# Cross attention on one core: a pair of score banks shifted by matmul, two single banks shifted by ScalarE's bias

## The chip, the cores and the metric

The kernel runs on one core of one Trainium2 chip. The time is in device microseconds of that core, from start to end of one execution; the profile's span runs from its first to its last instruction and is a little shorter.

## The reference

A small perceiver: two layers over `x` (2 x 128 rows of 128 features) with a context `ctx_1024` (2 x 2048 rows). Each layer is a cross attention, a self attention and a feed-forward part. The change is in the second layer's cross attention, whose softmax runs over the queries (`axis=1`), not over the keys:

```python
q = (queries @ Wq + bq).reshape(N, L, H, D)      # N = 2, L = 128, H = 16 heads, D = 8
k = (keys @ Wk + bk).reshape(N, S, H, D)         # S = 2048
v = (values @ Wv + bv).reshape(N, S, H, D)
sm = jnp.einsum('nlhd,nshd->nlhs', q, k) / math.sqrt(D)
sm = jax.nn.softmax(sm, axis=1)
attn = jnp.einsum('nlhs,nshd->nlhd', sm, v).reshape(N, L, H * D)
return attn @ Wo + bo
```

## The kernel before

Everything is written out by hand, one program for each engine, joined by semaphores; each engine runs its own list strictly in order. In the cross attention the 2 x 2048 keys are cut into `TILES` = 32 tiles of 128. In a tile the keys lie on the 128 partitions, so that the softmax over queries is a reduction along a row. The 16 heads are four groups g of four heads (`G`, `GH`); a group's scores are one matmul of 512 columns (4 heads x 128 queries) into one PSUM bank.

Group number k = 4 t + g counts groups over all tiles, and group k uses bank k % 6 (`SBANKS`). For each group, in this order: TensorE computes the scores (`scores`, L1260). VectorE takes the maximum of each of the four heads, a 128 x 4 result from 128 x 512 (`maxima`, L892, tile `mD`). TensorE subtracts it with a second matmul into the same bank, minus the identity times the maxima repeated over the queries (`shift`, L1267). ScalarE exponentiates with the scale 1/sqrt(8) as a constant. For even k this is one instruction over 512 columns (`exps`, L671); for odd k it is one instruction of 128 columns for each head, each followed by a read of ScalarE's accumulator, which gives the sum (`exps_heads`, L680, tile `z`). ScalarE goes through half tiles (`UNITS` = 64) of one even and one odd group.

The sums of the even groups are made elsewhere: GpSimd folds the exponentials twice (`half` L515, `quart` L522) and VectorE sums what is left (`sums`, L897). VectorE takes the reciprocal of all 16 sums of a tile (`sums_reciprocal`, L910), GpSimd scales the values by it (`scale_values`, L508), and TensorE multiplies them with the exponentials into one bank for the batch (`apply`, L1279, three tiles later, `ALAG`). The exponentials of four tiles are kept (`TSLOTS`). TensorE issues scores three groups ahead of the shifts (`AHEAD`).

Ahead of the stage, queries are built from `PS` and the bias column `vcol` (L882) and spread over head groups (L876, L650). After it, `heads_out(b)` on VectorE masks the heads (L917) and `project_heads(b)` on TensorE projects them (L1287). The names arena (exponentials), big (values, before that keys and queries of the self attention), PS (PSUM), vs (scaled values) and quart are tiles. Elsewhere, ScalarE instructions whose bias is a column of a tile show it as an operand, as in `PS,vcol` or `PS,nmax`.

## Time and profile before

| | |
|---|---|
| median of 3 runs | 233.88 us (231.83 to 234.68) |
| the profiled execution | 231.84 us, span 230.0 us |
| granted TensorE clock | 1.00 of 2.4 GHz |
| TensorE busy | 216.9 us (94%) |
| VectorE busy | 168.9 us (73%) |
| ScalarE busy | 154.4 us (67%) |
| GpSimd busy | 106.0 us (46%) |

Busy time is the union of an engine's instructions. The instructions of an engine overlap by a little, and matmuls by more, so the distance from start to start is what one costs when they follow each other, and the duration is the time until its result is there. The stage of the change lies in the middle of the span.

### The profile page before, as it was taken

What the parts mean: (1) busy time and instruction counts of PE and PEld (TensorE: products, weight loads), DVE (VectorE), ACT (ScalarE), POOL (GpSimd) and SP (SyncE); (2) the same over time, 40 slices, a digit from 0 to 9 for tenths busy, and PEclk for the clock granted to TensorE, in tenths of its full rate; (3) what the DMA queues carried; (4) which work ended last, traced back from release to release, by engine and by line L of the source; (5) the groups of instructions that cost most, each with busy time, mean ns of one, the idle gap of its engine ahead of it and who ended that gap; (6) DMA issues with size and microseconds to landing.
All of it is one profiled execution on the core that took longest, in us unless ns stands there. A gap on an engine that the chain in (4) does not pass through costs nothing.

```text
span 230.0 us, 5226 instructions
## 1 busy us (share of the span) xinstructions
PE 216.9 (94%) x1692; PEld 145.1 (63%) x1692; DVE 168.9 (73%) x382; ACT 154.4 (67%) x679; POOL 106.0 (46%) x162
## 2 busy tenths in 40 slices
PE   5998898999997899999999999999998899999995
PEld 5865874474885445555555555555545469769994
DVE  2284665756648999999999999999985466466664
ACT  2246228537667999999999999999990155152331
POOL 4799015401120668777778777778761250200000
PEclk9999999999999999999999999999999999999999
DMA  6845007944910145497778433330000000000000
GB/s 183 296 90 108 0 0 205 235 117 121 287 50 6 34 113 140 111 214 148 190 133 254 115 93 94 93 93 3 1 1 3 0 3 3 0 0 3 0 0 23
DMA packets 36056, 20.47 MB, mean 89 GB/s; under 512 B 4761, under 2 KB 35134, under 8 KB 35902
## 3 DMA queue, kind: packets, MB, share of 16 engines
q1 hardware_dynamic: 35886, 20.08, 33.7%
q8 instruction: 13, 0.21, 0.4%
q14 instruction: 13, 0.11, 0.2%
q10 hardware_dynamic: 144, 0.07, 0.1%
HBM read 15.55 MB, written 4.33 MB: 86 GB/s over the span
## 4 chain that ended last, share of the span: by engine, by line
PE 68%; POOL 10%; issue 8%; DVE 6%; ACT 6%; DMA 1%; POOLq 0%; DVEq 0%; ACTq 0%
PE PS L1267 15%; PE PS L1279 14%; PE PS L1260 11%; PE PS L1398 3%; PE PS L1399 3%; PE PS L1077 3%; PE PS L1413 3%; ACT arena L680 3%; PE PS L1037 3%; POOL spread_r L465 2%; PE PS L1333 2%; PE PS L1176 2%; POOL vm L482 1%; ACT arena L671 1%; POOL minus_head L452 1%
## 5 line engine op out<-in xcount | busy, mean ns | idle before, releaser
L892 DVE TENSOR_REDUCE mD<-PS 128x4 fp32r<-128x512 f32 x128 | 82.7, 670 | 3.0 <-PE PS L1260 1.0
L680 ACT ACTIVATE arena<-PS 128x128 f32<-128x128 f32 x256 | 71.7, 357 | 0.0
L680 ACT ACTIVATION_READ_ACCUMULATOR arena<-PS 128x1 f32 x256 | 64.6, 290 | 0.0
L1267 PE MATMUL PS<-mD,minus_r 128*128 128x512 f32 x128 | 54.6, 428 | 0.3 <-DVE mD L892 0.3
L1260 PE MATMUL PS<-qst,kst 128*128 128x512 f32 x128 | 51.3, 402 | 2.5 <-DVE qst L876 1.2
L515 POOL TENSOR_TENSOR half<-arena 128x512 f32<-128x512 f32 x31 | 39.5, 1275 | 13.0 <-ACT arena L671 13.0
L671 ACT ACTIVATE arena<-PS 128x512 f32<-128x512 f32 x64 | 42.4, 662 | 0.0
L1267 PEld LDWEIGHTS PS<-mD,minus_r 128*128 128x128 f32 x128 | 24.0, 187 | 22.9 <-DVE mD L892 20.8
L1279 PE MATMUL PS<-arena,vs 128*32 128x256 f32 x512 | 33.8, 385 | 0.0
L1260 PEld LDWEIGHTS PS<-qst,kst 128*128 128x128 f32 x128 | 24.0, 188 | 8.6 <-ACT arena L680 3.4
L508 POOL TENSOR_TENSOR vs<-big,rz 128x128 f32<-128x128 f32 x32 | 13.0, 406 | 23.1 <-DVE rz L910 23.1
L1279 PEld LDWEIGHTS PS<-arena,vs 128*32 128x32 f32 x512 | 13.6, 109 | 15.8 <-POOL vs L508 9.6
L422 POOL TENSOR_TENSOR rstd<-mv,mhalf 128x2 f32<-128x2 f32 x6 | 4.2, 702 | 41.2 <-DVE mv L755 41.2
L522 POOL TENSOR_TENSOR quart<-half 128x256 f32<-128x256 f32 x31 | 22.7, 732 | 0.1
L720 ACT ACTIVATE arena<-PS,vcol 128x256 f32<-128x256 f32 (+1 forms) x17 | 7.9, 473 | 14.0 <-PE PS L1399 14.0
L897 DVE TENSOR_REDUCE z<-quart 128x8 f32<-128x256 f32 x31 | 13.0, 420 | 2.8 <-POOL quart L522 0.7
L982 DVE SCALAR_TENSOR_TENSOR arena<-PS,vcol,arena 128x256 f32<-128x256 f32 (+1 forms) x17 | 8.2, 483 | 8.2 <-ACT arena L720 8.2
L539 ACT COPY xnT<-PS 128x256 f32<-128x256 f32 x5 | 1.9, 373 | 13.6 <-PE PS L1308 8.2
L1398 PE MATMUL PS<-xnT,cxT 128*128 128x256 f32 x32 | 9.8, 387 | 0.0
L1413 PE MATMUL PS<-wd,arena 128*128 128x128 f32 x64 | 9.5, 276 | 0.1
L1399 PE MATMUL PS<-xnT,cxT 128*128 128x256 f32 x32 | 9.5, 379 | 0.0
L570 ACT COPY cxT<-PS 128x512 f32<-128x512 f32 x4 | 2.3, 586 | 10.6 <-PE PS L1044 10.6
(228 smaller groups left out, 356.5 us busy)
## 6 DMA issues: line engine op xcount, KB each, us to landing
kst<-kscr SPq DMA_DIRECT2D x64, 128.0 KB, 2.7
kscr<-khi SPq DMA_DIRECT2D x8, 256.0 KB, 3.5
kscr<-arena SPq DMA_DIRECT2D x8, 256.0 KB, 3.5
cx<-in_ctx_dram SPq DMA_DIRECT2D x2, 512.0 KB, 4.9
cx<-in_ctx_dram SPq DMA_DIRECT2D x1, 1024.0 KB, 7.4
wxq<-in_L_xattn_Wq_dram SPq DMA_DIRECT2D x4, 64.0 KB, 4.1
qst<-qsel SPq DMA_DIRECT2D x16, 16.0 KB
w<-in_L_attn_qkv_w_dram SPq DMA_DIRECT2D x1, 192.0 KB, 2.8
```

The costliest lines, as they stand in the source:

```text
L508: nc.gpsimd.tensor_tensor(vs[:, t % TSLOTS, :, :].rearrange("p g (h d) -> p (g h) d", h=GH), vx[:, t // NT, t % NT, :].rearrange("p (h d) ...
L515: nc.gpsimd.tensor_tensor(half[:, t % 2, :, :, :], ex[:, t % TSLOTS, 0:G:2, :, 0:T // 2], ex[:, t % TSLOTS, 0:G:2, :, T // 2:T], ALU.add). ...
L522: nc.gpsimd.tensor_tensor(quart[:, t % TSLOTS, :, :, :], half[:, t % 2, :, :, 0:T // 4], half[:, t % 2, :, :, T // 4:T // 2], ALU.add).the ...
L671: nc.scalar.activation(ex[:, t % TSLOTS, k % G, :, :].rearrange("p h t -> p (h t)"), PS[:, k % SBANKS, :], ACT.Exp, scale=SCALE).then_inc( ...
L680: last = nc.scalar.activation(ex[:, t % TSLOTS, k % G, h, :], PS[:, k % SBANKS, T * h:T * h + T], ACT.Exp, scale=SCALE, accum_out=z[:, t % ...
L892: v.tensor_reduce(mD[:, k % MSLOTS, :], PS[:, k % SBANKS, :].rearrange("p (h t) -> p h t", h=GH), AX.X, ALU.max).then_inc(d_max_ready, 1)
L1260: mm(PS[:, k % SBANKS, :], kst[:, t // 2 % KPAIRS, G * (t % 2) + g, :], qst[:, t // NT, g, :, :].rearrange("p h t -> p (h t)"), start=True ...
L1267: mm(PS[:, k % SBANKS, :], minus_r[:, :], mD[:, k % MSLOTS, :, None].broadcast_to([128, GH, T]), start=False, stop=True, skip_group_check= ...
L1279: last = mm(PS[32 * g:32 * g + 32, 6 + t // NT, 2 * T * part:2 * T * part + 2 * T], vs[:, t % TSLOTS, g, :], ex[:, t % TSLOTS, g, 2 * part ...
L1398: mm(PS[0:rows, 2 * (n % 3), 0:B * T], lg_, xf, start=True, stop=True)
L1399: mm(PS[0:rows, 2 * (n % 3), B * T:2 * B * T], lu, xf, start=True, stop=True).then_inc(f_gate_up_ready, 1)
L1413: last = mm(PS[:, 6 + b, 0:D], hh[:, n % 3, T * b:T * b + T] if n else hh[0:I, 0, T * b:T * b + T], wd[:, n - 1, :] if n else wds[:, :], s ...
```

## The change

Of the four groups of a tile, groups 2 and 3 become a pair and groups 0 and 1 become singles. The pair has two adjacent banks, 2 and 3 for even tiles, 4 and 5 for odd ones. It gets one maximum over 1024 columns (`pair_max`), two shift matmuls behind one wait (`shift`), and one exponential over 1024 columns (`pair_exps`). Its sums are folded as those of the even groups were. A single always uses its own bank, 0 or 1. Its maximum is written negated (`single_max`, tile `msingle`), no matmul shifts it, and the four exponentials of its heads take the negated maximum as their bias (`single_exps`). Since the bias is added after the scale, the scale 1/sqrt(8) moves into the queries: into the copy of the transposed queries, and into a new bias column `vcol_q`, made by one VectorE instruction much earlier. On GpSimd `scale_values` moves behind the second fold. The sums of tile 30 move ahead of `heads_out(0)`. The last tile takes its pair first.

ScalarE over the first tiles of the stage, before. L557 is the last copy of values.

```order
L557 COPY big<-PS 128x512 x2
L671 ACTIVATE arena<-PS 128x512
L680 ACTIVATE arena,z<-PS 128x128 x4
L671 ACTIVATE arena<-PS 128x512
L680 ACTIVATE arena,z<-PS 128x128 x4
```

The same place in the changed kernel:

```order
L560 COPY big<-PS 128x512 x2
L684 ACTIVATE arena,z<-PS,msingle 128x128 x8
L675 ACTIVATE arena<-PS 128x1024
L684 ACTIVATE arena,z<-PS,msingle 128x128 x8
L675 ACTIVATE arena<-PS 128x1024
```

A tile was twice one wide and four head instructions; it is now eight head instructions, each with `msingle` as a further operand, and one of double width.

TensorE in the middle of the stage, one tile before:

```order
L1279 MATMUL PS<-arena,vs 32x256 x7
L1267 MATMUL PS<-mD,minus_r 128x512 [waits d_max_ready]
L1260 MATMUL PS<-qst,kst 128x512 [waits d_exp_sums_ready]
L1267 MATMUL PS<-mD,minus_r 128x512 [waits d_max_ready]
L1260 MATMUL PS<-qst,kst 128x512 [waits d_exp_ready,d_keys_loaded0]
L1267 MATMUL PS<-mD,minus_r 128x512 [waits d_max_ready]
L1260 MATMUL PS<-qst,kst 128x512 [waits d_exp_sums_ready]
L1267 MATMUL PS<-mD,minus_r 128x512 [waits d_max_ready]
L1260 MATMUL PS<-qst,kst 128x512 [waits d_exp_ready]
L1279 MATMUL PS<-arena,vs 32x256 [waits d_vscaled_ready]
```

and one tile of the changed kernel:

```order
L1263 MATMUL PS<-qst,kst 128x512 [waits d_exp_sums_ready]
L1263 MATMUL PS<-qst,kst 128x512 [waits d_exp_ready]
L1263 MATMUL PS<-qst,kst 128x512
L1290 MATMUL PS<-mpair,minus_r 128x512 [waits d_pair_max]
L1290 MATMUL PS<-mpair,minus_r 128x512
L1263 MATMUL PS<-qst,kst 128x512 [waits d_exp_sums_ready]
L1303 MATMUL PS<-arena,vs 32x256 [waits d_vscaled_ready]
L1303 MATMUL PS<-arena,vs 32x256 x7
```

Shifts and scores no longer alternate. The next pair's scores stand ahead of this pair's shifts, group 0's scores behind them, and the value matmuls between the scores of group 0 and of group 1.

VectorE in the middle of the stage, before:

```order
L897 TENSOR_REDUCE z<-quart 128x2x4 [waits d_quarters_ready]
L892 TENSOR_REDUCE mD<-PS 128x4 [waits d_shifted_ready,d_scores_ready] x2
L910 RECIPROCAL rz<-z 128x16 [waits d_vscaled_ready,d_exp_sums_ready,d_sums_ready]
L892 TENSOR_REDUCE mD<-PS 128x4 [waits d_shifted_ready,d_scores_ready] x2
L897 TENSOR_REDUCE z<-quart 128x2x4 [waits d_quarters_ready]
```

and in the changed kernel:

```order
L898 TENSOR_REDUCE mpair<-PS 128x8 [waits d_pair_scored]
L903 TENSOR_REDUCE msingle<-PS 128x4 [waits d_single_scored]
L908 TENSOR_REDUCE z<-quart 128x8 [waits d_quarters_ready]
L903 TENSOR_REDUCE msingle<-PS 128x4 [waits d_single_scored]
L919 RECIPROCAL rz<-z 128x16 [waits d_vscaled_ready,d_exp_sums_ready,d_sums_ready]
```

Four maxima a tile have become three, the first of double size, and the sums stand between the maxima of the two singles.

```diff
-        mD = sb("mD", [128, MSLOTS, GH], F32R)
+        mpair = sb("mpair", [128, 2, 2, GH], F32R)
+        msingle = sb("msingle", [128, 2, GH])
+        vcol_q = sb("vcol_q", [128, G])
...
+        def d_pair_banks(t):
+            return slice(2 + 2 * (t % 2), 4 + 2 * (t % 2))
...
-                    sp.wait_ge(d_scores_ready, 2 * G * (n - KPAIRS) + 2 * G)
+                    sp.wait_ge(d_pair_scored, 2 * (n - KPAIRS) + 2)
+                    sp.wait_ge(d_single_scored, 4 * (n - KPAIRS) + 4)
...
             for t in range(TILES - 1):
-                gp.wait_ge(d_exp_ready, 2 * t + 2)
-                nc.gpsimd.tensor_tensor(half[:, t % 2, :, :, :], ex[:, t % TSLOTS, 0:G:2, :, 0:T // 2],
-                                        ex[:, t % TSLOTS, 0:G:2, :, T // 2:T], ALU.add).then_inc(d_halves_ready, 1)
-                if t >= 1:
-                    scale_values(t - 1)
+                gp.wait_ge(d_exp_ready, t + 1)
+                nc.gpsimd.tensor_tensor(half[:, t % 2, :, :, :], ex[:, t % TSLOTS, 2:G, :, 0:T // 2],
+                                        ex[:, t % TSLOTS, 2:G, :, T // 2:T], ALU.add).then_inc(d_halves_ready, 1)
                 gp.wait_ge(d_halves_ready, t + 1)
                 if t >= TSLOTS:
                     gp.wait_ge(d_sums_ready, t - TSLOTS + 1)
                 nc.gpsimd.tensor_tensor(quart[:, t % TSLOTS, :, :, :], half[:, t % 2, :, :, 0:T // 4],
                                         half[:, t % 2, :, :, T // 4:T // 2], ALU.add).then_inc(d_quarters_ready, 1)
+                if t >= 1:
+                    scale_values(t - 1)
...
-            xnT_copy(2)
+            act.wait_ge(xnT_psum_ready, 3)
+            nc.scalar.activation(xnT[:, :, :], PS[:, 7, 0:B * T].rearrange("p (b t) -> p b t", b=B), ACT.Copy,
+                                 scale=SCALE).then_inc(xnT_ready, 1)
...
-            def exps(u):
-                t, k = u // 2, 2 * u
-                act.wait_ge(d_shifted_ready, k + 1)
+            def pair_exps(t):
+                act.wait_ge(d_shifted_ready, t + 1)
                 if t >= TSLOTS:
                     act.wait_ge(d_applied, t - TSLOTS + 1)
                     act.wait_ge(d_quarters_ready, t - TSLOTS + 1)
-                nc.scalar.activation(ex[:, t % TSLOTS, k % G, :, :].rearrange("p h t -> p (h t)"), PS[:, k % SBANKS, :],
-                                     ACT.Exp, scale=SCALE).then_inc(d_exp_ready, 1)
-
-            def exps_heads(u):
-                t, k = u // 2, 2 * u + 1
-                act.wait_ge(d_shifted_ready, k + 1)
+                nc.scalar.activation(ex[:, t % TSLOTS, 2:G, :, :].rearrange("p g h t -> p (g h t)"),
+                                     PS[:, d_pair_banks(t), :].rearrange("p a s -> p (a s)"), ACT.Exp).then_inc(d_exp_ready, 1)
+
+            def single_exps(t, g):
+                act.wait_ge(d_single_max, 2 * t + g + 1)
                 if t >= TSLOTS:
+                    act.wait_ge(d_applied, t - TSLOTS + 1)
                     act.wait_ge(d_rsums_ready, t - TSLOTS + 1)
                 for h in range(GH):
-                    last = nc.scalar.activation(ex[:, t % TSLOTS, k % G, h, :], PS[:, k % SBANKS, T * h:T * h + T],
-                                                ACT.Exp, scale=SCALE,
-                                                accum_out=z[:, t % TSLOTS, k % G, h:h + 1])
+                    last = nc.scalar.activation(ex[:, t % TSLOTS, g, h, :], PS[:, g, T * h:T * h + T], ACT.Exp,
+                                                bias=msingle[:, g, h:h + 1], accum_out=z[:, t % TSLOTS, g, h:h + 1])
                 last.then_inc(d_exp_sums_ready, 1)
 
-            for u in range(UNITS):
-                exps(u)
-                exps_heads(u)
+            for t in range(TILES):
+                if t == TILES - 1:
+                    pair_exps(t)
+                single_exps(t, 0)
+                single_exps(t, 1)
+                if t < TILES - 1:
+                    pair_exps(t)
...
+            link(v.tensor_scalar(vcol_q[:, :], vcol[:, V_XQ:V_XQ + G], SCALE, None, ALU.mult))
...
-                                           vcol[:, V_XQ + g:V_XQ + g + 1],
+                                           vcol_q[:, g:g + 1],
...
-            def maxima(k):
-                dve.wait_ge(d_scores_ready, k + 1)
-                if k >= MSLOTS:
-                    dve.wait_ge(d_shifted_ready, k - MSLOTS + 1)
-                v.tensor_reduce(mD[:, k % MSLOTS, :], PS[:, k % SBANKS, :].rearrange("p (h t) -> p h t", h=GH),
-                                AX.X, ALU.max).then_inc(d_max_ready, 1)
+            def pair_max(t):
+                dve.wait_ge(d_pair_scored, t + 1)
+                v.tensor_reduce(mpair[:, t % 2, :, :], PS[:, d_pair_banks(t), :].rearrange("p a (h t) -> p a h t", h=GH),
+                                AX.X, ALU.max).then_inc(d_pair_max, 1)
+
+            def single_max(t, g):
+                dve.wait_ge(d_single_scored, 2 * t + g + 1)
+                v.tensor_reduce(msingle[:, g, :], PS[:, g, :].rearrange("p (h t) -> p h t", h=GH),
+                                AX.X, ALU.max, negate=True).then_inc(d_single_max, 1)
...
             def last_sums(t):
-                for n in range(2):
-                    dve.wait_ge(d_exp_ready, 2 * t + n + 1)
-                    last = v.tensor_reduce(z[:, t % TSLOTS, 2 * n, :], ex[:, t % TSLOTS, 2 * n, :, :], AX.X, ALU.add)
-                last.then_inc(d_sums_ready, 1)
+                dve.wait_ge(d_exp_ready, t + 1)
+                v.tensor_reduce(z[:, t % TSLOTS, 2:G, :], ex[:, t % TSLOTS, 2:G, :, :], AX.X, ALU.add).then_inc(d_sums_ready, 1)
...
-            for u in range(UNITS):
-                t = (u - SLAG) // 2
-                if u >= SLAG and u % 2 == SLAG % 2:
-                    sums(t)
-                for k in (2 * u, 2 * u + 1):
-                    maxima(k)
-                if u >= SLAG and u % 2 == SLAG % 2:
-                    sums_reciprocal(t)
+            single_max(0, 0)
+            single_max(0, 1)
+            pair_max(0)
+            for t in range(TILES):
+                if t + 1 < TILES:
+                    pair_max(t + 1)
+                    single_max(t + 1, 0)
+                if t >= 1:
+                    sums(t - 1)
+                if t + 1 < TILES:
+                    single_max(t + 1, 1)
+                if t >= 1:
+                    sums_reciprocal(t - 1)
             heads_out(0)
-            sums(TILES - 2)
-            sums_reciprocal(TILES - 2)
             last_sums(TILES - 1)
             sums_reciprocal(TILES - 1)
...
-            def scores(k):
-                t, g = k // G, k % G
-                if k < G:
+            def scores(t, g, bank):
+                if t == 0:
                     pe.wait_ge(d_queries_dve_ready, 2 * (g // 2 + 1))
                     pe.wait_ge(d_queries_act_ready, 2 * (g // 2 + 1))
                     pe.wait_ge(d_q_parts_ready, g + 1)
-                if k == G:
+                return mm(PS[:, bank, :], kst[:, t // 2 % KPAIRS, G * (t % 2) + g, :],
+                          qst[:, t // NT, g, :, :].rearrange("p h t -> p (h t)"),
+                          start=True, stop=(g < 2), skip_group_check=True)
+
+            def pair_scores(t):
+                if t == 1:
                     pe.wait_ge(v_rows_ready, 6)
                 if t == NT:
                     pe.wait_ge(d_queries_spread, 16 * 16)
-                if k % (2 * G) == 0:
+                if t % 2 == 0:
                     pe.wait_ge(d_keys_loaded[t // 2 % KPAIRS], 64 * (t // 2 // KPAIRS + 1))
-                if k >= SBANKS:
-                    pe.wait_ge(d_exp_sums_ready if k % 2 else d_exp_ready, (k - SBANKS) // 2 + 1)
-                mm(PS[:, k % SBANKS, :], kst[:, t // 2 % KPAIRS, G * (t % 2) + g, :],
-                   qst[:, t // NT, g, :, :].rearrange("p h t -> p (h t)"),
-                   start=True, stop=False, skip_group_check=True).then_inc(d_scores_ready, 1)
-
-            def shift(k):
-
-                pe.wait_ge(d_max_ready, k + 1)
-                mm(PS[:, k % SBANKS, :], minus_r[:, :], mD[:, k % MSLOTS, :, None].broadcast_to([128, GH, T]),
-                   start=False, stop=True, skip_group_check=True).then_inc(d_shifted_ready, 1)
+                if t >= 2:
+                    pe.wait_ge(d_exp_ready, t - 1)
+                scores(t, 2, 2 + 2 * (t % 2))
+                scores(t, 3, 3 + 2 * (t % 2)).then_inc(d_pair_scored, 1)
+
+            def single_scores(t, g):
+                if t == 0:
+                    pe.wait_ge(d_keys_loaded[0], 64)
+                else:
+                    pe.wait_ge(d_exp_sums_ready, 2 * (t - 1) + g + 1)
+                scores(t, g, g).then_inc(d_single_scored, 1)
+
+            def shift(t):
+
+                pe.wait_ge(d_pair_max, t + 1)
+                for n in range(2):
+                    last = mm(PS[:, 2 + 2 * (t % 2) + n, :], minus_r[:, :], mpair[:, t % 2, n, :, None].broadcast_to([128, GH, T]),
+                              start=False, stop=True, skip_group_check=True)
+                last.then_inc(d_shifted_ready, 1)
...
-            for k in range(AHEAD):
-                scores(k)
+            single_scores(0, 0)
+            single_scores(0, 1)
+            pair_scores(0)
             values(7)
-            for k in range(2 * UNITS):
-                shift(k)
-                if k + AHEAD < 2 * UNITS:
-                    scores(k + AHEAD)
-                if k % 4 == 3 and k // 4 >= ALAG:
-                    apply(k // 4 - ALAG)
+            for t in range(TILES):
+                if t + 1 < TILES:
+                    pair_scores(t + 1)
+                shift(t)
+                if t + 1 < TILES:
+                    single_scores(t + 1, 0)
+                if t >= ALAG:
+                    apply(t - ALAG)
+                if t + 1 < TILES:
+                    single_scores(t + 1, 1)
             project_heads(0)
...
```

## Rows read from the trace of the kernel before

**Rows 1.** The timeline of ScalarE, start and tenth half tile: start us, duration us, engine, line.

```profile
73.29 0.60 ACT L671 ACTIVATE arena<-PS 128x512 f32<-128x512 f32 x1
...
86.60 0.98 ACT L671 ACTIVATE arena<-PS 128x512 f32<-128x512 f32 x1
```

**Rows 2.** Busy us of each engine in two stretches, then the granted clock.

```profile
144.00:156.00 12.00, 12.00 (x92) 6.79 (x88) 11.52 (x24) 12.00 (x70) 8.74 (x12) 1.00 0.31 89
...
70.00:71.00 1.00, 0.00 (x0) 0.00 (x0) 0.96 (x4) 0.92 (x4) 0.00 (x0) 1.00 0.00 0
```

**Rows 3.** The timeline of VectorE, first maxima and one tile mid-stage.

```profile
70.70 1.88 DVE L892 TENSOR_REDUCE mD<-PS 128x4 fp32r<-128x512 f32 x3
...
77.97 0.68 DVE L892 TENSOR_REDUCE mD<-PS 128x4 fp32r<-128x512 f32 x1
...
137.60 0.42 DVE L897 TENSOR_REDUCE z<-quart 128x8 f32<-128x256 f32 x1
137.94 1.44 DVE L892 TENSOR_REDUCE mD<-PS 128x4 fp32r<-128x512 f32 x2
139.29 0.24 DVE L910 RECIPROCAL rz<-z 128x16 f32<-128x16 f32 x1
139.45 1.22 DVE L892 TENSOR_REDUCE mD<-PS 128x4 fp32r<-128x512 f32 x2
140.74 0.42 DVE L897 TENSOR_REDUCE z<-quart 128x8 f32<-128x256 f32 x1
```

**Rows 4.** The timeline of TensorE in the same tile.

```profile
138.25 0.39 PE L1260 MATMUL PS<-qst,kst 128*128 128x512 f32 x1
...
139.15 0.39 PE L1260 MATMUL PS<-qst,kst 128*128 128x512 f32 x1
...
140.07 1.07 PE L1279 MATMUL PS<-arena,vs 128*32 128x256 f32 x16
```

**Rows 5.** The timeline of ScalarE in the same tile.

```profile
138.95 0.27 ACT L680 ACTIVATE arena<-PS 128x128 f32<-128x128 f32 x1
139.10 0.20 ACT L680 ACTIVATION_READ_ACCUMULATOR arena<-PS 128x1 f32 x1
139.20 0.28 ACT L680 ACTIVATE arena<-PS 128x128 f32<-128x128 f32 x1
...
139.95 0.62 ACT L671 ACTIVATE arena<-PS 128x512 f32<-128x512 f32 x1
140.43 0.32 ACT L680 ACTIVATE arena<-PS 128x128 f32<-128x128 f32 x1
```

**Rows 6.** ScalarE's groups of one form: busy us, mean ns, idle before.

```profile
L704 ACT ACTIVATE qt<-PS,norm_eps 128x128 f32<-128x128 f32 x2 | 0.7, 368 | 1.0 <-PE PS L1176 1.0
...
L614 ACT CAST mT<-PS 128x128 fp32r<-128x128 f32 x1 | 0.3, 266 | 0.6 <-PE PS L1129 0.6
```

**Rows 7.** The timeline of ScalarE, instructions with and without a bias tile.

```profile
15.99 1.97 ACT L574 ACTIVATE arena<-PS,nmax 128x2048 f32<-128x2048 f32 x1
17.86 0.20 ACT L574 ACTIVATION_READ_ACCUMULATOR arena<-PS,nmax 128x1 f32 x1
...
43.99 2.06 ACT L618 ACTIVATE arena<-PS 128x512 f32<-128x512 f32 x4 [1.21 <-PE PS L1136]
...
54.38 0.68 ACT L552 ACTIVATE arena<-PS,vcol 128x512 fp32r<-128x512 f32 x1
54.95 0.69 ACT L545 ACTIVATE khi<-PS,vcol 128x512 fp32r<-128x512 f32 x1
```

**Rows 8.** The timeline at the end of the stage.

```profile
172.75 0.27 ACT L680 ACTIVATION_READ_ACCUMULATOR arena<-PS 128x1 f32 x1
172.78 1.21 DVE L902 TENSOR_REDUCE z<-arena 128x4 f32<-128x512 f32 x2
...
176.22 0.69 DVE L917 TENSOR_TENSOR otmp<-PS,mask 128x512 f32<-128x512 f32 x1 [1.94 <-PE PS L1279]
```

**Rows 9.** TensorE's weight loads for the scores fed by L837 (key spreads).

```profile
38.06 0.34 PEld L1120 LDWEIGHTS PS<-big,q0T 32*128 32x128 f32 x8 [0.94 <-ACT q0T L602]
```

15 lines of the change are left out of this document (6 added, 9 removed).

## The prediction

> **What bounds the kernel now.** I read the slices of the page first, then the stage they point at. The cross-attention stage runs from the first exponential at 73.29 us [rows 1] to the last sum read at 172.75 + 0.27 = 173.02 us [rows 8]: 99.7 us for 32 tiles, 3.117 us a tile, over two fifths of the span. In its middle TensorE and ScalarE are busy all the time, VectorE 96%, GpSimd 73%, at a granted clock of 1.00 [rows 2], so shares do not tell who sets the pace. The timeline of one tile does.
>
> VectorE repeats every 140.74 - 137.60 = 3.14 us [rows 3]. One 512-wide maximum takes 0.60 us start to start when nothing holds it ((1.88 - 0.68) / 2 in the run of three at 70.70 us). Four of them, 0.34 for the sums and 0.16 for the reciprocal make 2.90. TensorE: score and shift matmuls start (139.15 - 138.25) / 4 = 0.225 us apart; eight of them and 1.07 of value matmuls make 2.87 [rows 4]. ScalarE: an exponential over 512 columns occupies 140.43 - 139.95 = 0.48 us before the next instruction starts, a head (128 columns and the read of its accumulator) 139.20 - 138.95 = 0.25 [rows 5]. That is 2 x 0.48 + 8 x 0.25 = 2.96. ScalarE is slower than this, though: in the first nine half tiles, where it never waits, the same exponential grows from 0.60 to 0.98 us [rows 1], so completions lag behind the starts. They come every ((86.60 + 0.98) - (73.29 + 0.60)) / 9 = 1.521 us, or 3.04 us a tile. **ScalarE bounds the stage**, within 0.1 us, and the ring of score, maximum, shift and exponential adds the last 0.1. Whatever makes ScalarE slower reaches the end in full; whatever makes the others faster is worth at most that 0.1.
>
> **The change part by part.**
>
> *Shift matmuls, 128 to 64.* TensorE loses 2 x 0.225 = 0.45 us a tile: 6 x 0.225 + 1.07 = 2.42. It was not the bound; worth nothing by itself.
>
> *Maxima.* Two of four become one over 1024 columns. Bounds: no more than two of today's, 1.20, and one plus 512 bare columns. A sum over 512 columns lasts 0.65 us (two in a run take 1.21 and overlap by the 0.08 seen above, [rows 8]) and one over 256 lasts 0.42 [rows 3], so a column is (0.65 - 0.42) / 256 = 0.9 ns and the low end 0.60 + 0.46 = 1.06. I take 1.13. VectorE then needs 1.13 + 2 x 0.60 + 0.34 + 0.16 = 2.83. Hidden under ScalarE.
>
> *One exponential over 1024 columns for two over 512.* The cost of a column from a 2048-wide and a 512-wide ScalarE instruction with a bias tile is (1.97 - 0.68) / 1536 = 0.84 ns [rows 7]. So it occupies 0.48 + 512 x 0.84 ns = 0.91 us, against 2 x 0.48 = 0.96: a gain of 0.05 a tile.
>
> *The bias.* The eight head exponentials of a tile keep their number and size but now take `bias=msingle[...]`, a column in SBUF, where they had constants only. No head with a bias is in this trace; its neighbours bracket it. (a) Alone on the engine, 128 columns with the bias `norm_eps` last 368 ns, without a pointer 266 [rows 6]: +0.10. (b) Back to back, 512 columns with the bias `vcol` start 54.95 - 54.38 = 0.57 us apart, four without one (2.06 - 0.60) / 3 = 0.487 apart [rows 7]: +0.083, so it is not hidden behind the instruction before. (c) With an accumulator: 2048 columns with the bias `nmax` hand over to their accumulator read after 17.86 - 15.99 = 1.87 us, which is 1.72 of columns and 0.15; a head does so after 139.10 - 138.95 = 0.15, which is 0.107 of columns and 0.05 [rows 5, 7]: +0.10. I take 0.09, near (b), the only back-to-back one, and keep 0.083 and 0.104 as ends. Eight a tile make 0.72 us.
>
> The Trainium skill (ScalarE: Activation LUTs, section What ACT_TABLE_LOAD costs) says that each operand given as a pointer to a [128,1] column adds about 93 ns to an ACTIVATE. By that figure alone the eight would add 0.74 us a tile; the rows agree, and they decide. It is the rule that speaks against this change, since it counts instructions and not columns.
>
> *ScalarE's tile then.* By starts: 8 x (0.25 + 0.09) + 0.91 = 3.63. By completions (a half tile of 1.521 is 0.487 and four heads of 0.2585): 8 x 0.3485 + 0.487 + 0.43 = 3.70. I take 3.67. Ends: 8 x 0.333 + 0.91 = 3.57, and 8 x 0.3625 + 0.917 = 3.82.
>
> *Do the others keep up at 3.67?* Banks 0 and 1 have one buffer each, so head group 0 of the next tile is scored only when ScalarE has read this one. From there ScalarE has group 1 (1.38) and the pair (0.91) to do, 2.3 us. Meanwhile: 0.1 for the signal, 0.4 from score to VectorE, 0.7 for the maximum, 0.1 for the signal, 1.3 us; VectorE may still be at the pair's maximum, which began as soon as the last pair was exponentiated, and adds 0.1. That leaves 0.9 us. Group 1 stands behind the value matmuls on TensorE (1.07) and then has 1.1 us to spare. The new wait of a head group on `d_applied` is met by those same value matmuls, over some 0.8 us before it. GpSimd was 73% busy of 3.14 a tile [rows 2], 2.29, and has the same instructions; `scale_values` behind the quarters is read three tiles later. The loads of keys now wait for both kinds of score, but still run about four tiles ahead. SP's queue holds nothing urgent behind them. All hidden, so the stage costs 32 x (3.67 - 3.117) = +17.7 us. If this cover were gone, the price is the second rival's.
>
> *Start.* ScalarE is held by its value copies until 73.29 whatever comes first, and group 0's maximum can be taken at 70.70 [rows 3] as now: 0.
>
> *End.* Before, 176.22 - 173.02 = 3.20 us lie between the last sum and the last masking of heads, most of it three tiles of value matmuls. Now `heads_out(0)` stands behind `sums(30)`, and the 1.2 us of `last_sums` [rows 8] still follow it, so the last reciprocal and the three value products come a little later: +0.4, ends 0 and +1.
>
> *Elsewhere.* `vcol_q` is one linked VectorE instruction of four columns ahead of the key spreads, some 0.3 us as an estimate from the 0.24 of the equally small reciprocal [rows 3]. The matmuls fed by the spreads sat idle for 0.94 us until 38.06, and what came last was ScalarE's q0T [rows 9]: hidden; without that cover +0.3. The scale in the queries' transpose copy is a constant, 0.
>
> **Sum:** +17.7 + 0.4 = +18.1 us. The profiled execution took 231.84 us, 1.84 around its span of 230.0: 231.84 + 18.1 = 249.9. The median shown is 233.88, and by it the sum is 252.0; three runs spread over 2.85 us, about as much as 1 to 2%, below which a measurement of this kernel hardly tells a change. I forecast 250.5. Its own ends: 32 x (3.57 - 3.117) + 0 = +14.5 on 231.84 gives 246.3, 32 x (3.82 - 3.117) + 1.3 = +23.8 on 233.88 gives 257.7.
>
> **The rivals.**
>
> *The bias costs nothing in this place.* Its fetch could run while the accumulator of the head before is read, 0.10 us of each head [rows 5]. Against it: (c) pays it ahead of its own read, and (b) pays it with a neighbour queued. Then ScalarE needs 8 x 0.2585 + 0.917 = 2.985, VectorE 2.83, and with up to the 0.1 of the ring the tile takes 2.99 to 3.09: 32 x (3.117 - 3.04) = 2.5 us less, 229 to 231 us: not slower, and over 2% faster only if the ring's 0.1 goes too and the lag of completions with it (2.91 a tile: 225). It decides at (3.04 - 2.985) / 8 = 0.007 us a head: only below that does ScalarE gain. Chance 0.09. Half hidden (0.045), the tile takes 3.35 and the time is about 240: 0.07.
>
> *The single banks add waits.* TensorE's order puts group 0's scores behind the shift, and the shift behind the next pair's scores, which wait for ScalarE. If VectorE or TensorE come late by more than the 0.9 us of slack, ScalarE idles each tile. Today's ring costs 0.1 a tile with six banks in turn; 0.3 a tile would give 250 + 9.6 = 260. For it: fewer buffers per group. Against: VectorE has 0.84 us a tile of spare, TensorE 1.25. Chance 0.06.
>
> *TensorE's clock falls* because it now waits a third of the time. Here it stood still for the whole of 70 to 71 us at a granted clock of 1.00 [rows 2], longer than any single wait to come. At the lower level of 1.2 GHz its tile would double to 4.84 and bound the stage: 32 x (4.84 - 3.117) = +55, 287 us. The Trainium skill (TensorE: Matmul & The Clock Gate, section Why this matters for your kernels) warns of idle gaps between bursts of matmuls; the trace here shows none that cost the clock. Chance 0.02.
>
> **How the numbers follow.** Bias paid in full 0.76, half 0.07, hidden 0.09, added waits 0.06, clock 0.02. The first one's own range, 246 to 258, holds about nine tenths of its cases. To reach 0.8 I go down to 243, for a cheaper bias in part, and stop at 257.5. Slower by over 2%: 0.76 + 0.06 + 0.06 + 0.02, less a little, 0.88; within 2%: 0.09; faster: 0.03.
>
> **What would show it.** After: heads with `msingle` about 0.34 us start to start, 0.25 of it up to the accumulator read; pair exponentials 1024 wide, about 1.03 us long; tile period 3.6 to 3.8; no waits named at ScalarE; VectorE and TensorE with waits on ScalarE of 0.8 and 1.2 us a tile, where they had almost none; granted clock 1.00. I am wrong if heads follow each other by 0.25 to 0.28, or if ScalarE idles between the pair and group 0.

## The result, and the profile after

| | before | after |
|---|---|---|
| median | 234.28 us (4 runs, 231.83 to 234.77) | 254.44 us (4 runs, 252.58 to 255.21) |
| the profiled execution | 231.84 us, span 230.0 us | 254.80 us, span 253.1 us |
| mean granted TensorE clock | 1.00 | 0.978 |

The ratio is 1.0897, with an interval of 1.0832 to 1.0963: the change costs 9%.

The page of the changed kernel: busy times, the granted clock in the slices, and ScalarE's two groups of exponentials in the stage.

```profile
PE 216.6 (86%) x1628; PEld 138.4 (55%) x1628; DVE 169.4 (67%) x350; ACT 173.4 (69%) x647; POOL 107.1 (42%) x162
...
PEclk9998899999997999999999999999998899999999
...
L684 ACT ACTIVATE arena<-PS,msingle 128x128 f32<-128x128 f32 x256 | 103.8, 813 | 0.0
...
L675 ACT ACTIVATE arena<-PS 128x1024 f32<-128x1024 f32 x32 | 47.9, 1497 | 0.1
```

ScalarE is 19 us busier than the 154.4 of before, the other three within 1.1 us of what they were. It hardly waits in the stage (the last column is the idle time before an instruction, 0.1 us in all) and carries the largest share of the chain that ended last, 40%. The 813 ns of a head must not be read as its price: instructions overlap here by up to three. The timeline gives the price by the distance of starts. ScalarE, two places of the stage (start, duration, engine, line):

```profile
75.29 0.37 ACT L684 ACTIVATE arena<-PS,msingle 128x128 f32<-128x128 f32 x1
...
78.04 1.07 ACT L675 ACTIVATE arena<-PS 128x1024 f32<-128x1024 f32 x1
78.94 0.43 ACT L684 ACTIVATE arena<-PS,msingle 128x128 f32<-128x128 f32 x1
...
137.73 0.90 ACT L684 ACTIVATE arena<-PS,msingle 128x128 f32<-128x128 f32 x1
...
138.09 0.89 ACT L684 ACTIVATE arena<-PS,msingle 128x128 f32<-128x128 f32 x1
138.34 0.73 ACT L684 ACTIVATION_READ_ACCUMULATOR arena<-PS,msingle 128x1 f32 x1
138.43 0.90 ACT L684 ACTIVATE arena<-PS,msingle 128x128 f32<-128x128 f32 x1
...
140.49 1.59 ACT L675 ACTIVATE arena<-PS 128x1024 f32<-128x1024 f32 x1
141.44 0.89 ACT L684 ACTIVATE arena<-PS,msingle 128x128 f32<-128x128 f32 x1
...
193.93 0.25 ACT L684 ACTIVATION_READ_ACCUMULATOR arena<-PS,msingle 128x1 f32 x1
```

A head starts 0.34 to 0.36 us after the one before it (138.43 - 138.09 = 0.34), where it was 0.25 [rows 5]. The addition sits ahead of the accumulator read: 0.25 us to it, where it was 0.15; from the read to the next head it is 0.09, where it was 0.10. The pair takes 0.90 at first and 0.95 in the middle. A tile is 141.44 - 137.73 = 3.71 us.

The waits of the stage, and the busy us of twelve of its microseconds (PE, PEld, DVE, ACT, POOL, then the clock):

```profile
PEld PS L1263 <- ACT arena L684: 34.1, 61, 1.6
DVE msingle L903 <- PE PS L1263: 13.4, 31, 1.0
...
DVE mpair L898 <- PE PS L1263: 9.3, 30, 0.7
```

```profile
134.00:146.00 12.00, 9.64 (x68) 4.52 (x68) 9.58 (x16) 12.00 (x57) 7.24 (x10) 1.00 0.48 133
```

Everyone waits for scores, and the scores wait for ScalarE to have read their bank. VectorE and TensorE, busy 96% and 100% in [rows 2], stand at 80%.

**Where the 23.1 us of span went.**

| part of the span | before | after | difference | forecast |
|---|---|---|---|---|
| up to the first exponential | 73.29 | 75.29 | +2.0 | 0 |
| the stage, first exponential to last sum | 99.7 | 118.9 | +19.2 | +17.7 |
| last sum to last masking of heads | 3.20 | 5.13 | +1.9 | +0.4 |
| the rest | 53.8 | 53.8 | 0 | 0 |

The table compares two profiles. In that of before, the fastest of its four executions, the clock never fell; in that of the changed kernel it did. The medians differ by less, 254.44 - 234.28 = 20.2 us.

The second row is the change. From the first group 0 at 75.29 to that of tile 30 at 185.89 there are 30 tiles, 3.687 us each. Another 0.8 us lie in the last tile, whose pair now comes first. Its chain, where it leaves ScalarE and comes back:

```profile
188.47 1.00 PE PS L1303 x16
189.47 0.43 PE PS L1263
189.90 0.45 PE PS L1290 x2
...
190.37 0.04 ACT arena L675
```

The pair exponential before had started at 188.65 and would have let the next in some 0.9 us later, at 189.55. It starts at 190.37, since its shift (L1290) stood behind a set of value matmuls (L1303) and a score.

The first and third rows are mostly TensorE's clock. In the changed kernel it fell three times: from 23 to 28 us, from 78 to 82, and from 194 to 198. The second fall cost nothing: the pairs around it start at 78.04, 81.68 and 85.32, 3.64 apart. A stretch of each of the other two, with TensorE's row just ahead of the first:

```profile
23.63 2.08 PE L1089 MATMUL PS<-cx,arena 128*128 128x128 f32 x8 [2.29 <-DVE arena L823]
```

```profile
24.00:26.00 2.00, 2.00 (x11) 2.00 (x11) 0.18 (x1) 0.00 (x0) 0.00 (x0) 0.50 0.00 0
...
195.00:196.00 1.00, 1.00 (x10) 0.41 (x13) 0.08 (x1) 0.00 (x0) 0.41 (x1) 0.50 0.00 0
```

The timeline around the last one:

```profile
192.42 0.42 DVE L908 TENSOR_REDUCE z<-quart 128x8 f32<-128x256 f32 x1 [1.63 <-POOL quart L523]
...
193.05 0.63 DVE L926 TENSOR_TENSOR otmp<-PS,mask 128x512 f32<-128x512 f32 x1
...
193.73 1.57 PE L1311 MATMUL PS<-wxo,otmp 128*128 128x128 f32 x8 [2.40 <-DVE otmp L926]
...
195.23 4.00 PE L1303 MATMUL PS<-arena,vs 128*32 128x256 f32 x48
...
199.31 0.69 DVE L926 TENSOR_TENSOR otmp<-PS,mask 128x512 f32<-128x512 f32 x1 [4.22 <-PE PS L1303]
```

TensorE stood still for 2.40 us until 193.73. It waited for VectorE to mask batch 0's heads (L926 at 193.05), and the changed order puts that behind the sums of tile 30 (L908), which wait for GpSimd to fold that tile's pair. Before, the masking stood ahead of those sums, and TensorE had no gap over 0.3 us there. VectorE before:

```profile
170.87 0.63 DVE L917 TENSOR_TENSOR otmp<-PS,mask 128x512 f32<-128x512 f32 x1
...
172.16 0.42 DVE L897 TENSOR_REDUCE z<-quart 128x8 f32<-128x256 f32 x1 [0.66 <-POOL quart L522]
```

Soon after the gap the granted clock is 0.50, the level of 1.2 GHz, and the three tiles of value matmuls that end the stage take 4.00 us.

The early fall lies in the first layer, whose instructions the change does not touch, behind a gap of 2.29 us. It is 1.7 of the +2.0: without it, in the profile of experiment 5, the same stage begins at 73.61. The other 0.3 is the change's, since ScalarE's last copy of values, just ahead of the stage, now waits 1.65 us for TensorE instead of 1.26, behind one more score matmul.

### The profile page after: what moved, and what is told of

It reads as the page before. It is cut to its first block, busy times and chain, and to the rows that moved or that the text cites. A ratio compares the mean times of both kernels' runs of the same rounds, so it can differ in the third digit from the quotient of the medians.

```text
span 253.1 us, 4893 instructions
## 1 busy us (share of the span) xinstructions
PE 216.6 (86%) x1628; PEld 138.4 (55%) x1628; DVE 169.4 (67%) x350; ACT 173.4 (69%) x647; POOL 107.1 (42%) x162
## 4 chain that ended last, share of the span: by engine, by line
ACT 40%; PE 34%; POOL 9%; issue 8%; DVE 6%; DMA 1%; POOLq 0%; DVEq 0%; ACTq 0%
ACT arena L684 31%; ACT arena L675 7%; PE PS L1263 6%; PE PS L1303 3%; PE PS L1427 3%; PE PS L1089 3%; PE PS L1428 3%; PE PS L1442 3%; PE PS L1049 2%; POOL spread_r L468 2%; PE PS L1362 2%; POOL vm L485 1%; PE PS L1311 1%; POOL minus_head L455 1%; PE PS L1082 1%
## 5 line engine op out<-in xcount | busy, mean ns | idle before, releaser
L684 ACT ACTIVATE arena<-PS,msingle 128x128 f32<-128x128 f32 x256 | 103.8, 813 | 0.0
L684 ACT ACTIVATION_READ_ACCUMULATOR arena<-PS,msingle 128x1 f32 x256 | 96.2, 653 | 0.0
L1263 PE MATMUL PS<-qst,kst 128*128 128x512 f32 x128 | 55.2, 474 | 23.1 <-ACT arena L675 12.7
L903 DVE TENSOR_REDUCE msingle<-PS 128x4 f32<-128x512 f32 x64 | 44.0, 688 | 13.4 <-PE PS L1263 13.4
L675 ACT ACTIVATE arena<-PS 128x1024 f32<-128x1024 f32 x32 | 47.9, 1497 | 0.1
L898 DVE TENSOR_REDUCE mpair<-PS 128x8 fp32r<-128x1024 f32 x32 | 39.2, 1224 | 9.5 <-PE PS L1263 9.3
L1303 PE MATMUL PS<-arena,vs 128*32 128x256 f32 x512 | 35.0, 396 | 0.0
L1303 PEld LDWEIGHTS PS<-arena,vs 128*32 128x32 f32 x512 | 13.9, 112 | 14.0 <-issue 8.7
L1290 PE MATMUL PS<-mpair,minus_r 128*128 128x512 f32 x64 | 19.5, 386 | 0.0
L1290 PEld LDWEIGHTS PS<-mpair,minus_r 128*128 128x128 f32 x64 | 12.2, 192 | 2.8 <-DVE mpair L898 0.2
L908 DVE TENSOR_REDUCE z<-quart 128x8 f32<-128x256 f32 x31 | 12.7, 409 | 1.6 <-POOL quart L523 1.6
L1089 PE MATMUL PS<-cx,arena 128*128 128x128 f32 x64 | 8.7, 296 | 2.3 <-DVE arena L823 2.3
L1427 PE MATMUL PS<-xnT,cxT 128*128 128x256 f32 x32 | 9.8, 387 | 0.0
```

Source lines behind the costliest of these rows:

```text
L675: nc.scalar.activation(ex[:, t % TSLOTS, 2:G, :, :].rearrange("p g h t -> p (g h t)"), PS[:, d_pair_banks(t), :].rearrange("p a s -> p (a ...
L684: last = nc.scalar.activation(ex[:, t % TSLOTS, g, h, :], PS[:, g, T * h:T * h + T], ACT.Exp, bias=msingle[:, g, h:h + 1], accum_out=z[:, ...
L898: v.tensor_reduce(mpair[:, t % 2, :, :], PS[:, d_pair_banks(t), :].rearrange("p a (h t) -> p a h t", h=GH), AX.X, ALU.max).then_inc(d_pair ...
L903: v.tensor_reduce(msingle[:, g, :], PS[:, g, :].rearrange("p (h t) -> p h t", h=GH), AX.X, ALU.max, negate=True).then_inc(d_single_max, 1)
L1089: last = mm(PS[:, 4 * b, 0:D], probsT[:, b, 512 * i + 128 * j:512 * i + 128 * j + 128], cx[:, b, 4 * i + j, :], start=(i == 0 and j == 0), ...
L1263: return mm(PS[:, bank, :], kst[:, t // 2 % KPAIRS, G * (t % 2) + g, :], qst[:, t // NT, g, :, :].rearrange("p h t -> p (h t)"), start=Tru ...
```

## The experiments

In all of them the ratio is to the kernel before, run on the same chip. The first asks whether anything beside the bias costs time. It leaves out the subtraction of the maximum for groups 0 and 1.

**1 (e1). The changed kernel without the bias.**

```diff
                     last = nc.scalar.activation(ex[...], PS[:, g, T * h:T * h + T], ACT.Exp,
-                                                bias=msingle[:, g, h:h + 1], accum_out=...)
+                                                accum_out=...)
```

> The changed kernel with the eight head exponentials of a tile left without their bias; so groups 0 and 1 are exponentiated unshifted, which leaves out part of the computation, and every other instruction, bank and wait stays. Theory A (the bias operand costs some 0.09 us in each head exponential): the tile falls from 3.71 us to 8 x 0.2585 + 0.92 = 2.99, or up to 3.09 with waits, and the time to 230 to 236 us. Theory B (the single banks and the new order of TensorE cost): the tile stays above 3.4 us and the time above 244 us, with ScalarE waiting between the pair and group 0.

Measured: 231.11 us, ratio 0.9904 (0.9852 to 0.9955). One tile of ScalarE, from pair to pair:

```profile
135.61 1.16 ACT L675 ACTIVATE arena<-PS 128x1024 f32<-128x1024 f32 x1
...
138.59 1.16 ACT L675 ACTIVATE arena<-PS 128x1024 f32<-128x1024 f32 x1
```

2.98 us, 0.73 less than with the bias, or 0.091 for each of eight heads. The whole stage takes 96.4 us, where it was 99.7 before. So in the stage the pair, the single banks and the new order cost nothing; over the whole kernel they gain 1%. The maxima are still made and waited for here, only not used.

**2 to 4 (e2, e3, e6). The bias alone, in the kernel before.** The column `norm_eps` holds a small constant, so nothing more is waited for and nothing else moves. Experiment 2 gives it to all eight heads of a tile, 3 to four of them, 4 to the two wide exponentials and no head.

```diff
 # 2
-                                                ACT.Exp, scale=SCALE,
+                                                ACT.Exp, bias=norm_eps[:, 0:1], scale=SCALE,
 # 3
+                                                ACT.Exp, bias=(norm_eps[:, 0:1] if h < 2 else 0.0), scale=SCALE,
 # 4, in exps
-                                     ACT.Exp, scale=SCALE).then_inc(d_exp_ready, 1)
+                                     ACT.Exp, bias=norm_eps[:, 0:1], scale=SCALE).then_inc(d_exp_ready, 1)
```

> The kernel before with one thing added: each head exponential takes norm_eps (1e-6) as its bias, which multiplies a head's exponentials and their sum alike. Theory A: ScalarE's tile grows from 3.04 to 3.04 + 8 x 0.09 = 3.76 us, so the time by 32 x (3.76 - 3.117) = 20.6 us, to some 254 us, ratio 1.09, with six rotating banks and all 128 shift matmuls in place. Theory B, or a bias fetched behind the accumulator read of the head before: within 2% of the kernel before.

> The kernel before with that bias on four of a tile's eight head exponentials. Theory A, a fixed price for each: ScalarE's tile is 3.04 + 4 x 0.09 = 3.40, the time 32 x (3.40 - 3.117) = 9.1 us longer, ratio 1.04. If the first pointer in a row were dear and the next cheap, or if there were a threshold, it would lie nearer to one of the ends, 1.00 or 1.09.

> The kernel before with the bias of 1e-6 on the two wide exponentials of a tile (512 columns) and none on the heads. If the pointer has a price per instruction, ScalarE's tile is 3.04 + 2 x 0.09 = 3.22 and the time 32 x (3.22 - 3.117) = 3.3 us longer, ratio 1.014. If it has a price per column (0.09 for each 128), the wide ones cost 0.36 each and the tile is 3.76, ratio 1.08 as with eight head biases.

Measured: 251.83 us, ratio 1.0776 (1.0709 to 1.0842); 242.0 us, 1.0348 (1.0287 to 1.0408); 236.28 us, 1.015 (1.0057 to 1.0242). The last ratio alone would not tell 2% from nothing; the tiles do. A tile of experiment 2:

```profile
136.15 1.61 ACT L671 ACTIVATE arena<-PS 128x512 f32<-128x512 f32 x1
...
139.91 1.61 ACT L671 ACTIVATE arena<-PS 128x512 f32<-128x512 f32 x1
```

The same of experiment 3, and then of experiment 4:

```profile
136.74 1.42 ACT L671 ACTIVATE arena<-PS 128x512 f32<-128x512 f32 x1
...
140.14 1.42 ACT L671 ACTIVATE arena<-PS 128x512 f32<-128x512 f32 x1
```

```profile
130.89 1.22 ACT L671 ACTIVATE arena<-PS,norm_eps 128x512 f32<-128x512 f32 x1
...
134.11 1.23 ACT L671 ACTIVATE arena<-PS,norm_eps 128x512 f32<-128x512 f32 x1
```

Tiles of 3.76, 3.40 and 3.22 us, for eight, four and two biases. From four to eight is (3.76 - 3.40) / 4 = 0.09 us a bias; from two to four (3.40 - 3.22) / 2 = 0.09. The two of experiment 4 are four times as wide as a head and cost the same, so the price is by the instruction and not by the column. Experiment 2 has the same clock of 1.00 as the kernel before, and its span is 249.5 - 230.0 = 19.5 us longer, with no other edit than the operand.

**5 (e4). TensorE kept busy at the end.** The two matmuls write into a bank that nobody reads any more.

```diff
+            pe.wait_ge(d_exp_ready, TILES - 1)
+            for _ in range(2):
+                mm(PS[:, 2, :], ident[:, :], wT[:, 0:4, :]..., start=True, stop=True)
             project_heads(0)
```

> The changed kernel with two matmuls of 512 columns into the free bank 2, between the last shift and the projection of batch 0's heads, where TensorE idles for 2.4 us. If the fall of the granted clock at the end of the stage follows from that idle time, it is gone: the last 48 value matmul records take 2.8 us and not 4.0, and the time is 1 to 2 us shorter than the changed kernel's (ratio to before 1.08 to 1.085 where it was 1.090). If it does not follow from it, nothing changes, or 0.3 us are lost.

Measured: 252.6 us, ratio 1.080 (1.074 to 1.086). The extra matmuls start at 190.60. The value matmuls, and the clock of their stretch:

```profile
194.17 2.80 PE L1303 MATMUL PS<-arena,vs 128*32 128x256 f32 x48
```

```profile
194.00:198.00 4.00, 3.19 (x53) 1.73 (x52) 1.33 (x5) 0.00 (x0) 0.41 (x1) 1.00 0.00 0
```

The same 48 value matmuls take 2.80 us instead of 4.00, the clock stays at 1.00, and the end takes 3.50 us instead of 5.13. With the gap filled the fall is gone, and with it 1.6 of the +1.9.

The gap comes from the order, and at most 0.4 us of it from the slower heads. In experiment 1, which has the order of the changed kernel and fast heads, it is 2.02 us, and no fall follows it in that profile:

```profile
170.01 1.16 PE L1311 MATMUL PS<-wxo,otmp 128*128 128x128 f32 x8 [2.02 <-DVE otmp L926]
```

Experiment 2 has the slow heads and the order of before, and its end takes 2.01 us, less than the 3.20 of the kernel before. So even the 3.50 of full clock is 1.5 more than the old order might need with these heads. No run masks batch 0's heads ahead of the sums of tile 30 in the changed kernel.

This profile also shows what a longer fall inside the stage costs. From 79 to 90 us the clock stood at half:

```profile
80.00:88.00 8.00, 7.12 (x20) 3.96 (x24) 6.24 (x11) 8.00 (x37) 4.72 (x6) 0.50 0.49 132
```

```profile
87.38 1.94 PE L1303 MATMUL PS<-arena,vs 128*32 128x256 f32 x16
...
89.43 0.37 ACT L684 ACTIVATE arena<-PS,msingle 128x128 f32<-128x128 f32 x1 [0.90 <-issue]
...
92.18 1.06 ACT L675 ACTIVATE arena<-PS 128x1024 f32<-128x1024 f32 x1
```

The pairs at 80.00, 83.64 and 87.28 still started 3.64 apart: TensorE had no value matmuls yet, as they run three tiles behind. The first ones take 1.94 us instead of 1.07. From tile 4 on the heads wait for value matmuls (`d_applied`), so ScalarE stands still for 0.90 us, and the next pair comes 4.90 us after the last one, 1.26 more than its neighbours. The stage takes 119.9 us here, against 118.9.

**6 and 7 (e5, e7). The shift of the singles by matmul, as before, in the new structure; and with experiment 5's edit.** The maximum is no longer negated, and no head has a bias. If the bias alone was at fault, this should be the best of both.

```diff
+            def shift_single(t, g):
+                pe.wait_ge(d_single_max, 2 * t + g + 1)
+                mm(PS[:, g, :], minus_r[:, :], msingle[:, g, :, None].broadcast_to([128, GH, T]),
+                   start=False, stop=True, skip_group_check=True).then_inc(d_single_shifted, 1)
...
                 shift(t)
+                shift_single(t, 1)
...
                     single_scores(t + 1, 1)
+                    shift_single(t + 1, 0)
```

> The changed kernel with the singles shifted by a matmul as the pair is: their maximum is kept with its sign, one shift matmul each, no bias. Nothing is left out. Theory A (only the bias operand made the changed kernel slow): ScalarE's tile is 2.99 us; TensorE needs 8 x 0.225 + 1.07 = 2.87, and the chain of a single (signal 0.1, score to VectorE 0.4, maximum 0.7, shift 0.5, signal 0.1 = 1.8 us) just fits into the 1.95 that ScalarE spends on the other group and the pair. So 3.0 to 3.15 us a tile, 229 to 236 us, ratio 0.985 to 1.01. Theory B (single buffers cannot carry a shift matmul): ScalarE waits at group 0 of each tile, 3.3 us a tile or more, over 238 us.

> The kernel with shifted singles and, in the idle time of TensorE at the end of the stage, the two extra matmuls into bank 2. Where the granted clock falls there, 1 to 2 us less than without them; where it does not, the same time or up to 0.5 us more.

Measured: 247.29 us, ratio 1.0604 (1.053 to 1.0678), and 248.24 us, 1.064 (1.0569 to 1.0711). ScalarE's wait in one tile of experiment 6, and its row of waits:

```profile
138.75 0.28 ACT L685 ACTIVATE arena<-PS 128x128 f32<-128x128 f32 x1 [0.44 <-PE PS L1297]
...
ACT arena L685 <- PE PS L1297: 13.9, 30, 0.5
```

The theory that only the bias costs missed: the tiles take 3.53 and 3.59 us in turn and not 3.0 to 3.15. The heads are cheap again, but ScalarE now waits in every tile, for a shift that stands last in TensorE's order. With one buffer to a single, score, maximum, shift and exponential are a chain in which each place in TensorE's list counts. The filler gains nothing here: in the profile of experiment 6 the gap at the end is 1.59 us, and the clock was 1.00 without it.

**8 (e8). The changed kernel once more**, beside experiments 6 and 7.

> The changed kernel once more, beside the others on one chip: ratio 1.08 to 1.095. Its stage should again be 32 tiles of 3.71 us; what differs from one execution to the next should be where the granted clock falls, at 24 us and at the end of the stage, by some 2 us each.

Measured: 255.7 us, ratio 1.094 (1.0867 to 1.1014). The stage takes 119.1 us, the end 5.17, and the clock falls again at 22 to 29 us, at 80 to 83 and at the end. The gap at 24 us is 3.97 us here, and the stage begins at 76.27; the gap at the end is 2.39. In the runs of the kernel before beside these, those with a clock of 0.999 or 1.00 had spans of 230.0 to 230.2 us and those with 0.985 had 232.8 to 233.0: a fall of the clock comes there too, in some executions, with 2.8 us more.

**9 (e9). Group 1's shift ahead of the pair's.**

```diff
-                shift(t)
                 shift_single(t, 1)
+                shift(t)
```

> The kernel with shifted singles, with one change of order on TensorE: group 1's shift stands between the next pair's scores and the pair's shifts instead of behind both. In the run without this, ScalarE stood still 0.45 us in each tile until that shift had passed two pair shifts, though its maximum had been there for 0.6 us. If only this order was at fault, the wait goes, the tile falls from 3.53 to about 3.08 us (floor 2.99) and the time by 14 us, to 231 to 235 us, ratio 0.99 to 1.01. If single buffers are too few for a shift matmul, a wait of the same size appears at group 0 instead and the tile stays over 3.3 us.

Measured: 242.99 us, ratio 1.0413 (1.0357 to 1.0468); tile 3.37 us. The wait has moved to group 0:

```profile
136.37 0.28 ACT L685 ACTIVATE arena<-PS 128x128 f32<-128x128 f32 x1 [0.26 <-PE PS L1297]
```

Its shift stands behind the value matmuls and group 1's scores. The order was one cause, but not the whole.

**10 (e10). The kernel before without the gap ahead of the early fall.** Just ahead of 24 us TensorE waits for VectorE, whose copies stand behind a small mask (`mask4`) that waits for GpSimd. VectorE and TensorE in the kernel before, then the edit:

```profile
22.81 0.18 DVE L812 TENSOR_REDUCE mask<-mask 128x4 f32<-128x16 f32 x1 [2.54 <-POOL onesm L470]
...
22.90 1.28 DVE L816 COPY arena<-PS 128x512 f32<-128x512 f32 x2
...
23.64 1.16 PE L1077 MATMUL PS<-cx,arena 128*128 128x128 f32 x8 [1.65 <-DVE arena L816]
```

```diff
-            dve.wait_ge(consts_pool_ready, 3)
-            v.tensor_reduce(mask4[:, :], mask16[:, :]..., AX.X, ALU.add).then_inc(consts_dve_ready, 1)
             for b in range(B):
...
                     v.tensor_copy(probsT[:, b, 512 * i:512 * i + 512], PS[:, 4 * b + i, :])...
+            dve.wait_ge(consts_pool_ready, 3)
+            v.tensor_reduce(mask4[:, :], mask16[:, :]..., AX.X, ALU.add).then_inc(consts_dve_ready, 1)
```

> The kernel before with one VectorE instruction moved, the sum that makes mask4, from ahead of the four copies of transposed probabilities to behind them. It waits for GpSimd until 22.8 us and holds back those copies, for which TensorE stands still 1.65 us from 22.0 to 23.6 us. That is also where the granted clock falls in some executions (24 to 28 us). Expected: 0.5 to 1.7 us less in an undisturbed execution, some 2 us more where the clock would have fallen; ratio 0.985 to 0.998.

Measured: 227.98 us, ratio 0.9789 (0.9737 to 0.984), span 226.1. It beats both kernels, by more than I expected, though the interval of its gain reaches from 1.6 to 2.6%. VectorE and the start of the stage:

```profile
18.27 0.69 DVE L814 COPY arena<-PS 128x512 f32<-128x512 f32 x1
...
69.36 0.60 ACT L671 ACTIVATE arena<-PS 128x512 f32<-128x512 f32 x1
```

The wait cost more than TensorE's gap of 1.65 us. The first copy came at 22.90 and comes at 18.27 now, the matmuls that need it follow at 18.94, and the stage begins 3.93 us earlier than in [rows 1], the whole gain. The clock goes along: all 18 executions of experiments 10 to 12, which have this edit, show a mean of 0.998 or more, while of the eleven of the kernel before beside experiment 10 six show 0.985 or 0.993.

The profiles also tell which executions fall at 24 us. The gap always ends at 23.6 to 23.7, since GpSimd's mask ends it. It begins where TensorE has done what it could do without the waiting copies, and that moves from one execution to the next. Gaps of 0.97 (experiment 1), 1.47 (4), 1.50 (6), 1.59 (7), 1.65 (kernel before), 1.75 (5) and 1.77 us (2) were followed by full clock, gaps of 2.29 (changed kernel), 2.42 (3), 3.73 (9) and 3.97 us (8) by half clock. An execution that comes there earlier pays for it.

**11 and 12 (e11, e12). All together, and the value matmuls parted.** Experiment 11 is 9 with the edits of 10 and 5. Experiment 12 also moves the last two of the eight pieces of a tile's value product behind group 1's scores and group 0's shift, so that these come earlier.

```diff
 # 12
                 if t >= ALAG:
-                    apply(t - ALAG)
+                    apply(t - ALAG, range(6))
...
                     shift_single(t + 1, 0)
+                if t >= ALAG:
+                    apply(t - ALAG, range(6, 8))
```

> The kernel with shifted singles and the shift in time, with mask4 moved and the two extra matmuls at the end of the stage. If the parts add up, the time of the one with the shift in time less 1 to 3 us; the best forecast is ratio 0.98 to 0.995, below both kernels.

> The kernel with all three additions (shifted singles, mask4 moved, two extra matmuls), and the last two of a tile's eight value matmuls moved behind the scores of group 1 and the shift of group 0. In the runs before this one ScalarE stood still 0.4 us in each tile of 3.37 us for group 0's shift, which was behind all value matmuls. By the durations of those runs TensorE can then serve group 0 by the time ScalarE has finished the pair: 3.05 to 3.15 us a tile, 7 to 10 us less than 237.5, that is 227.5 to 230.5 us, ratio 0.975 to 0.99, level with the kernel before with mask4 moved. If TensorE, 2.87 us of work in a tile of 3, cannot keep three waits in time with one buffer each, the tile stays over 3.25 us and the time over 234 us.

Measured: 237.47 us, ratio 1.0205 (1.0152 to 1.0258), tile 3.38; and 253.7 us, 1.0887 (1.0836 to 1.0937), tile 3.98. Both missed, 12 by far. TensorE in one tile of 12, and the wait that it leaves at ScalarE:

```profile
133.73 0.62 PE L1309 MATMUL PS<-arena,vs 128*32 128x256 f32 x4
...
136.07 1.06 PE L1309 MATMUL PS<-arena,vs 128*32 128x256 f32 x12
...
ACT arena L685 <- PE PS L1297: 23.8, 27, 0.9
```

Twelve records take 1.06 us, as long as the sixteen did (1.07, [rows 4]), and the four that were moved take another 0.6. A set goes to four groups of 32 columns, and by these durations it costs the same with only two of them in it. The move bought nothing and cost about 0.6 us of TensorE in every tile (1.06 + 0.62 - 1.07).

## Why the prediction was right, and where it was off

- **ScalarE bounds the stage.** Shown. It does not wait in the stage after the change, but for the last tile, and experiments 2 to 4 slow nothing but ScalarE and lengthen the tile by 0.09 us for each bias.
- **The bias, +0.09 us a head, 0.72 a tile.** Shown, by taking it out (0.091, experiment 1) and by adding it (0.09, experiments 2 to 4). It is paid ahead of the accumulator read, as (c) had it. The Trainium skill (ScalarE: Activation LUTs, section What ACT_TABLE_LOAD costs) puts about 93 ns on each pointer operand, whatever the columns; the trace agrees, with 0.09 for 128 columns and for 512, and it holds where every second instruction is an accumulator read.
- **The pair's exponential, 0.91.** It was 0.90 early and 0.95 in the middle; its duration was 1.07 early and 1.59 later, not 1.03.
- **ScalarE's tile, 3.67.** The mean over 30 tiles is 3.687 and the steady one 3.71. Of the two sums, the one by starts (3.63) held for the first nine tiles (78.94 - 75.29 = 3.65, and pairs 3.64 apart), while durations grew; the one by completions (3.70) is the steady pace after that. I took the middle, which the mean nearly bears out. This makes 0.5 of the missing us.
- **Maxima, 1.13 for the pair.** From the pair's maximum at 139.26 us to the next at 140.40 it is 1.14.
- **The others keep up.** Right for 31 tiles: VectorE waits 13.4 + 9.3 = 22.7 us over 31, 0.73 a tile (0.8 forecast), and no wait is named at ScalarE. Wrong for the last, whose pair comes first and waits 0.8 us behind value matmuls. I followed the order of a tile in the middle and not that of the last one. That the slack is thin, experiments 6 and 9 show: one more matmul in the ring, and ScalarE waits.
- **Start, 0.** It was +0.3 by the change (73.61 in experiment 5) and +1.7 by a fall of the clock at 24 us that both kernels can have (experiment 3, built on the kernel before, has it too and begins its stage at 74.69). That it came in this profile and not in that of before is chance. The 0.3 is the first pair's second score, ahead of the last value matmuls on TensorE, for which ScalarE waited anyway. I counted VectorE's side there and not TensorE's.
- **End, +0.4.** This step failed: it was +1.9. I saw that `heads_out(0)` now stands behind `sums(30)` and priced the delay of the last products alone. But TensorE waits for those heads, stands still for 2.40 us and comes back at half its clock, in a place where it is on the path to the end. With work in the gap the end is 3.50 us, +0.3. That this lies so near +0.4 is in part luck: I kept the 3.20 of the fast heads as the base, and with slow heads and the old order it is 2.01 (experiment 2).
- **The clock rival.** I gave it 0.02 for the whole stage and did not ask what a short fall would do at its edges. The case that I held against it, the idle microsecond of 70 to 71 [rows 2], belongs to a gap of 1.21 us, and I called it longer than any wait to come; the one at the end has 2.40. The Trainium skill (TensorE: Matmul & The Clock Gate, section Why this matters for your kernels) warns of idle gaps between bursts; the trace agrees at the end, with 2.40 us of gap, then 0.50. Inside the stage a fall is free only while TensorE keeps up with ScalarE at half clock. My 4.84 us for such a tile was near: the one tile of experiment 5 that had its value matmuls at half clock took 4.90.
- **The sum.** +18.1 forecast, +23.1 between the two profiles: 0.5 of tile, 0.8 of last tile, 1.5 of end and 2.0 of start are missing, with 0.2 of rounding. The mechanism was right and its size near; of the rest the clock made some 3.3 (1.7 at the start, 1.6 at the end), the two ends of TensorE's list 1.1, the tile 0.5. Experiment 2 has the bias alone. Against it the changed kernel gains 1.6 us in the stage (118.9 for 120.5) and loses 3.1 at the end (5.13 for 2.01) and 2.1 at the start (75.29 for 73.21).
- **The rivals that fell:** a free or half hidden bias (heads would follow each other by 0.25 to 0.30), and waits of the single banks (none before the last tile).

## What to carry to other kernels

Before a matmul or another step is replaced by an operand "for free", find the engine that sets the pace and count the instructions there that get the operand: eight small ones at 0.09 us outweigh what three other engines save. Where an instruction's duration grows along a stage, take its pace from completions, and walk the order of the first and last iterations apart from that of the middle. Where an instruction moves on one engine's list, as the masking of heads did here, look which engine waits for it and for how long. At each edge of a stage that another engine bounds, look how long TensorE idles and what of it comes next on the path.
